# Layer 1's gated activation: one scalar-engine function into PSUM in place of a sigmoid and a vector product

## The chip, the cores and the metric

The kernel runs on one core of a Trainium2 chip. The metric is the device time of one execution in microseconds (us), lower is better. TensorE is called PE here, the weight loads of PE are PEld, VectorE is DVE, ScalarE is ACT, GpSimd is POOL, and SP is the engine that only issues DMAs and waits.

## The reference, cut to what matters

Two layers of a gated cross-attention block with a mixture of experts. The input has 2 x 1024 tokens of width 256. Each layer does `x += tanh(g) * attention(layernorm(x), ctx)` and then `x += tanh(g) * experts(layernorm(x))`. The change touches the experts of layer 1 alone, which send each token to 4 of 8 experts:

```
gate_up = einsum('nd,ejd->nej', x, gate_up_proj) + gate_up_proj_bias   # 2 x 512 wide
gate, up = split(gate_up, 2, axis=-1)
gate = minimum(gate, 7)
up = clip(up, -7, 7)
act = (up + 1.0) * gate * sigmoid(1.702 * gate)
out = einsum('nei,edi->ned', act, down_proj) + down_proj_bias
y = einsum('ned,ne->nd', out, combine)
```

Layer 0's experts (2 of 8 for each token) use `relu` and a hidden width of 1024.

## The kernel before, in words

Each layer has an attention stage over 16 tiles of 128 tokens, which also routes the tokens and scatters their normalised rows into one region of DRAM for each expert, and then an experts stage. The experts stage of layer 1 walks over 71 tiles of 128 rows (layer 0: 39 tiles). Rows of one expert lie in consecutive tiles, and a table made on the chip tells for each tile its expert, its place in DRAM, and whether an expert begins there.

All five engines run the same software pipeline, with semaphores between them; `expert_steps` (line 307) unrolls the steps by eight in a loop, and the order within a step is written out by hand. `h_t` is the tile before `t`, `y_t` the one before that, `n` the next one. In step `s` of layer 1 PE does, in this order:

- the transposes of the first half of the hidden columns of tile `h_t` (line 1453, two 128x128 transposes; they wait for `glu_hid`),
- the second product of tile `y_t` (line 1295, twelve matmuls, and the bias at line 1442),
- a wait for `split_done`, that is for the weights of the expert of `t`,
- the transposes of the other half of `h_t` (line 1453 again),
- the first product of `t` in two halves, each six matmuls of 512 columns (line 1295) and a bias (line 1426), into PSUM banks 1 and 2. Each half holds 256 columns of `gate` and the 256 columns of `up` that go with them,
- the transposes of the rows of tile `n` (line 1287).

DVE first makes `hT_lo` (line 1179) for `h_t`. Then, for each half of tile `t`, it clamps `gate` out of PSUM into `gate_s` in SBUF (line 1195), clamps `up` into `up_s` in SBUF (line 1197), waits for ACT's sigmoid, multiplies `gate_s` by it (line 1202), and makes `hid = (up_s + 1) * gate_s` (line 1208). In the second half `row_low` (line 1162, `xT_lo` of tile `n`) stands ahead of the wait for the sigmoid. ACT copies the result of the second product to `y` (line 777), makes `hT_hi` (line 783), the sigmoid of the first half (line 799), `xT_hi` of the next tile (line 770), and the sigmoid of the second half. All of `gate_s`, `up_s` and `sig_s` are in SBUF.

All products are split in a high and a low part. So when an expert begins, POOL makes the weights of the expert after it ready in the buffer just freed: `split` (line 506) issues a small DMA (line 509), writes `w_hi` (line 512) and `w_lo` (line 516), each one instruction over 128x4096 elements of SBUF, and then loads the next raw weights (line 503). POOL also scatters each finished tile `y` to DRAM (line 644), in the same order of steps: the split that begins with tile `a` comes behind the scatter of tile `a - 1`. In layer 1 the loop does six such splits; the weights for the first two experts are made ahead of it. Counted with the reference's own router, the eight experts of layer 1 have 1, 9, 16, 6, 15, 3, 12 and 7 tiles, and two tiles are empty. In layer 0 they have 4, 3, 6, 2, 7, 3, 4 and 6.

Layer 0 has the same steps, but `hid` is made of one `max` on DVE (line 1187, out of PSUM) and one `Relu` on ACT (line 789, out of PSUM).

Of the kernel before, what the change touches and what calls it, by code (L numbers as in the profile page):

```python
# [24 lines left out]
ALU = mybir.AluOpType  # L25
ACT = mybir.ActivationFunctionType
# [36 lines left out]
def build_program(nc, a):  # L63
    with ExitStack() as ctx:
# [6 lines left out]
        def dram(name, shape, dt=F32):  # L71
# [100 lines left out]
        wkv = probs[:, 1, 0:2 * KD * D].rearrange("p (w k n) -> p w k n", w=2, k=KD)  # L172
        gate_s = probs[:, 1, 0:512]
        up_s = probs[:, 1, 512:1024]
        sig_s = probsT[:, 0:512]
        GH = SC // 2
        hT_hi = sb("hT_hi", [P, WIDE], R32)
        hT_lo = sb("hT_lo", [P, WIDE], R32)
# [65 lines left out]
        rows_loaded = [sem(f"rows_loaded{r}") for r in range(4)]  # L244
        y_scattered = [sem(f"y_scattered{r}") for r in range(8)]
        (y_at_done, mT_ready, mT_hi_done, mT_lo_done, hid_ready, hid_dve, hid_act, gate_done,
         sig_done, up_done, glu_done, glu_hid, hT_ready, hT_hi_done, hT_lo_done, y_ready, y_done) = [
            sem(n) for n in (
                "y_at_done", "mT_ready", "mT_hi_done", "mT_lo_done", "hid_ready", "hid_dve",
                "hid_act", "gate_done", "sig_done", "up_done", "glu_done", "glu_hid", "hT_ready",  # L250
                "hT_hi_done", "hT_lo_done", "y_ready", "y_done")]


        def need(eng, s, count):

            if isinstance(count, int) and count <= 0:
                return
            eng.wait_ge(s, count)
# [83 lines left out]
        for c in range(KD):  # L342
            h = c * HC
            while h < (c + 1) * HC:
                n = min((c + 1) * HC, (h // HPB + 1) * HPB) - h
                pieces.append((c, h, n))
                h += n
        SCORE_BANK, PT_BANK = 2, 5
        full = H // HPB
        rest = H - full * HPB  # L350

# [334 lines left out]
        def _(act):  # L686
# [77 lines left out]
            def experts(l):  # L764
                halves = KH[l] // 4

                def row_part(t):
                    need(act, hid_ready, (t.at + MBASE[l]) * 2)
                    need(act, mT_ready, t.at + MBASE[l] + 1)
                    act.activation(xT_hi[:, :], ps[:, 0, 0:D], ACT.Copy).then_inc(mT_hi_done, 1)  # L770

                def step(j, s):
                    t, n, h_t, y_t = [row_tile(l, j, s, lag) for lag in (0, -1, 1, 2)]
                    if y_t:
                        need(act, y_scattered[y_t.slot8], y_count(l, y_t))
                        need(act, y_ready, y_t.at + (MBASE[l] + 1))
                        act.activation(y[:, y_t.slot8, :], ps[:, 5, 0:D], ACT.Copy  # L777
                                       ).then_inc(y_done, 1)
                    if h_t:

                        for h in range(halves):
                            need(act, hT_ready, h_t.at * halves + (HBASE[l] + h + 1))
                            act.activation(hT_hi[:, h * SC:(h + 1) * SC], ps[:, 3 + h, :],  # L783
                                           ACT.Copy).then_inc(hT_hi_done, 1)
                    if t and l == 0:

                        need(act, hT_ready, t.at * 2)
                        need(act, hid_ready, t.at * 2 + 2)
                        act.activation(hid[:, SC:WIDE], ps[:, 2, :], ACT.Relu
                                       ).then_inc(hid_act, 1)  # L790
                    if t and l == 1:

                        need(act, glu_hid, t.at * 2)
                        for h in range(2):
                            half = slice(h * GH, (h + 1) * GH)
                            if h and n:
                                row_part(n)
                            need(act, gate_done, t.at * 2 + (h + 1))
                            act.activation(sig_s[:, half], gate_s[:, half], ACT.Sigmoid,  # L799
                                           scale=1.702).then_inc(sig_done, 1)  # L800
                    if n and not (t and l == 1):
                        row_part(n)

                act.wait_ge(table_ready, l + 1)
                for e in range(1, E, 2):
                    c = act.value_load(cnt_i[0:1, e:e + 1], min_val=0, max_val=N)
                    act.dma_start(dispatched[l][bass.ds(c + e * REGION, P), :],
                                  zero_rows[:, :]).then_inc(zeros_stored, 16)
                act.wait_ge(below_done, l + 1)
                act.activation(mix[:, :, 0:TOPK[l]], mix[:, :, 0:TOPK[l]], ACT.Exp  # L810
                               ).then_inc(expw_done, 1)
                row_part(Tile(None, 0))
                expert_steps(act, l, step)
# [19 lines left out]
        def _(dve):  # L833
# [318 lines left out]
            def experts(l):  # L1152
                halves = KH[l] // 4

                def place_of(t):
                    return dve.value_load(tab[0:1, PLACE, bass.ds(t.at, 1)], min_val=0,
                                          max_val=E - 1)

                def row_low(t):
                    G = t.at + MBASE[l]  # L1160
                    need(dve, mT_hi_done, G + 1)
                    dve.tensor_tensor(xT_lo[:, :], ps[:, 0, 0:D], xT_hi[:, :].bitcast(F32),  # L1162
                                      ALU.subtract).then_inc(mT_lo_done, 1)

                def keep_places(t, place):


                    gate(dve, y_scattered[t.slot8], y_count(l, t))
                    gate(dve, rows_loaded[t.slot], (t.quad + (uses(l, t.slot) + 1)) * 16)
                    dve.tensor_copy(y_at[:, t.slot8:t.slot8 + 1],  # L1170
                                    xm[:, t.slot, bass.ds(place + D, 1)]).then_inc(y_at_done, 1)

                def step(j, s):
                    t, n, h_t = [row_tile(l, j, s, lag) for lag in (0, -1, 1)]
                    place = place_of(n) if n else None
                    if h_t:
                        for h in range(halves):
                            need(dve, hT_hi_done, h_t.at * halves + (HBASE[l] + h + 1))
                            dve.tensor_tensor(  # L1179
                                hT_lo[:, h * SC:(h + 1) * SC], ps[:, 3 + h, :],  # L1180
                                hT_hi[:, h * SC:(h + 1) * SC].bitcast(F32), ALU.subtract
                            ).then_inc(hT_lo_done, 1)
                    if t and l == 0:

                        need(dve, hT_ready, t.at * 2)
                        need(dve, hid_ready, t.at * 2 + 1)
                        dve.tensor_scalar(hid[:, 0:SC], ps[:, 1, :], 0.0, None, ALU.max
                                          ).then_inc(hid_dve, 1)
                    if t and l == 1:

                        for h in range(2):
                            T = t.at * 2 + h
                            half = slice(h * GH, (h + 1) * GH)
                            need(dve, hid_ready, T + (MBASE[1] * 2 + 1))
                            dve.tensor_scalar(gate_s[:, half], ps[:, 1 + h, 0:GH], 7.0, None,  # L1195
                                              ALU.min).then_inc(gate_done, 1)
                            dve.tensor_scalar(up_s[:, half], ps[:, 1 + h, GH:2 * GH], 7.0, -7.0,
                                              ALU.min, ALU.max).then_inc(up_done, 1)
                            if h and n:
                                row_low(n)  # L1200
                            need(dve, sig_done, T + 1)
                            dve.tensor_tensor(gate_s[:, half], gate_s[:, half],  # L1202
                                              sig_s[:, half], ALU.mult).then_inc(glu_done, 1)
                            if h == 0:

                                need(dve, hT_ready, t.at + HBASE[1])
                            need(dve, glu_done, T + 1)
                            dve.scalar_tensor_tensor(  # L1208
                                out=hid[:, half], in0=up_s[:, half], scalar=1.0,
                                in1=gate_s[:, half], op0=ALU.add, op1=ALU.mult  # L1210
                            ).then_inc(glu_hid, 1)
                    if n:
                        if not (t and l == 1):
                            row_low(n)
                        keep_places(n, place)
                dve.wait_ge(table_ready, l + 1)
                row_low(Tile(None, 0))
                keep_places(Tile(None, 0), place_of(Tile(None, 0)))
                expert_steps(dve, l, step)
# [333 lines left out]
```

## Time and profile before

| | |
|---|---|
| median of 3 runs | 1381.06 us (1378.3 to 1381.27) |
| profiled execution | 1380.08 us, its span 1378.5 us |
| PE busy, PEld busy | 1076.6 us (78%), 936.2 us (68%) |
| DVE busy | 812.1 us (59%) |
| ACT busy | 414.4 us (30%) |
| POOL busy | 529.2 us (38%) |
| mean granted clock of PE | 0.884 of full speed |
| experts stage of layer 1 | from about 820 to 1332 us of the span |

The busy times are sums over stages with different limits; the change lies in one stage, and that stage has to be read by itself, by its timeline and its waits. Times of the rows below are us from the start of the span. A number in square brackets behind a row of a timeline is how long the engine had been idle before it, and what ended that idle time; the engine and line behind "<-" are the releaser.

### The profile page before, as it was taken

Reading aid. Unit: us, or ns where it says so; the run is one execution under the profiler, and the core shown is the slowest. Engines: PE = TensorE matmul, PEld = TensorE weight load, DVE = VectorE, ACT = ScalarE, POOL = GpSimd, SP = SyncE. Lnnn points to the kernel's source line nnn. Section 1 sums busy time; section 2 is a strip of 40 time slices with the busy share of each in tenths; the row PEclk is TensorE's granted clock in tenths of the full one; section 3 lists DMA queues with packets and bytes.
Section 4 is the critical chain, followed back from the end, with each engine's and each line's share of the span. In section 5 each row is a group of like instructions: output and inputs, shape, how many; then the busy total and the mean of one; then the engine's idle time right before and its main releaser. Section 6 shows DMA issues by size and latency. Waiting matters only on the chain.

```text
span 1378.5 us, 29029 instructions
## 1 busy us (share of the span) xinstructions
PE 1076.6 (78%) x6610; PEld 936.2 (68%) x6611; DVE 812.1 (59%) x2157; ACT 414.4 (30%) x910; POOL 529.2 (38%) x631
## 2 busy tenths in 40 slices
PE   1799993499799899648999735979978898689940
PEld 1788882488789799537888624768867776577730
DVE  3468777333223233557778647676777667767645
ACT  0345450133223233114445301323323232223310
POOL 5135446436461653422556634151152313531110
PEclk8799995699989999859899858989999899889985
DMA  7011111513222222231222232121112211221137
GB/s 211 12 32 56 46 44 47 198 36 109 81 91 98 89 97 93 38 107 39 90 90 93 79 102 79 51 84 51 45 43 89 96 46 37 89 100 43 40 111 270
DMA packets 62540, 112.17 MB, mean 81 GB/s; under 512 B 19240, under 2 KB 48424, under 8 KB 60245
## 3 DMA queue, kind: packets, MB, share of 16 engines
q0 software_dynamic: 13424, 64.85, 13.0%
q1 hardware_dynamic: 40932, 38.73, 9.9%
q10 hardware_dynamic: 8064, 7.38, 1.6%
q14 instruction: 91, 0.74, 0.2%
q8 instruction: 29, 0.48, 0.2%
HBM read 72.68 MB, written 38.24 MB: 80 GB/s over the span
## 4 chain that ended last, share of the span: by engine, by line
PE 57%; DVE 22%; issue 6%; ACT 5%; DMA 4%; POOL 4%; SPq 1%; DVEq 1%; POOLq 1%; ACTq 0%
PE ps L1295 37%; PE ps L1453 6%; DVE probs L1208 5%; PE ps L1362 5%; DVE probs L1202 4%; PE ps L1426 2%; DVE probs L1195 2%; PE ps L1287 2%; ACT probsT L799 2%; POOL w_lo L516 2%; DMA x<-attended 2%; PE ps L1319 1%; PE ps L1331 1%; PE ps L1386 1%; PE ps L1442 1%
## 5 line engine op out<-in xcount | busy, mean ns | idle before, releaser
L644 POOL DMA_INDIRECT results<-ysb,y_at x110 | 107.5, 977 | 498.7 <-ACT ysb L777 417.2
L1179 DVE TENSOR_TENSOR hT_lo<-ps,hT_hi 128x512 fp32r<-128x512 f32 x149 | 99.5, 689 | 222.0 <-ACT hT_hi L783 222.0
L1295 PE MATMUL ps<-w_hi,xT_hi 128*128 x440 | 189.7, 431 | 2.9 <-DVE xT_lo L1162 2.9
L1295 PE MATMUL ps<-w_hi,hT_hi 128*128 x596 | 180.7, 303 | 3.6 <-DVE hT_lo L1179 3.5
L1295 PE MATMUL ps<-w_lo,xT_hi 128*128 x440 | 178.6, 406 | 0.0
L1295 PE MATMUL ps<-w_hi,xT_lo 128*128 x440 | 178.0, 404 | 0.0
L1295 PE MATMUL ps<-w_lo,hT_hi 128*128 x596 | 170.5, 286 | 0.0
L1295 PE MATMUL ps<-w_hi,hT_lo 128*128 x596 | 170.3, 286 | 0.0
L1453 PE MATMUL ps<-ident,probs 128*128 128x128 f32 x596 | 103.1, 288 | 85.2 <-DVE probs L1208 60.4
L516 POOL TENSOR_TENSOR w_lo<-raw,w_hi 128x4096 fp32r<-128x4096 f32 x16 | 142.4, 8899 | 5.2 <-POOL w_hi L512 4.2
L1453 PEld LDWEIGHTS ps<-ident,probs 128*128 128x128 f32 x596 | 67.4, 144 | 103.6 <-DVE probs L1208 79.7
L1295 PEld LDWEIGHTS ps<-w_hi,hT_hi 128*128 128x128 f32 x596 | 115.3, 194 | 8.8 <-issue 7.6
L1295 PEld LDWEIGHTS ps<-w_lo,hT_hi 128*128 128x128 f32 x596 | 116.1, 195 | 0.0
L1295 PEld LDWEIGHTS ps<-w_hi,hT_lo 128*128 128x128 f32 x596 | 115.9, 194 | 0.0
L613 POOL DMA_INDIRECT dispatched<-rows,slot_at x96 | 95.8, 998 | 49.1 <-issue 22.4
L1208 DVE SCALAR_TENSOR_TENSOR probs<-probs 128x256 f32<-128x256 f32 x142 | 101.9, 718 | 10.3
L1295 PEld LDWEIGHTS ps<-w_hi,xT_hi 128*128 128x128 f32 x440 | 86.5, 197 | 27.4 <-issue 10.7
L777 ACT ACTIVATE ysb<-ps 128x256 f32<-128x256 f32 x110 | 42.4, 385 | 204.2 <-PE ps L1442 204.2
L799 ACT ACTIVATE probsT<-probs 128x256 f32<-128x256 f32 x142 | 59.4, 418 | 145.3 <-DVE probs L1195 144.8
L783 ACT ACTIVATE hT_hi<-ps 128x512 fp32r<-128x512 f32 x149 | 84.8, 594 | 53.0 <-PE ps L1453 52.8
L1295 PEld LDWEIGHTS ps<-w_hi,xT_lo 128*128 128x128 f32 x440 | 85.7, 195 | 20.6
L1295 PEld LDWEIGHTS ps<-w_lo,xT_hi 128*128 128x128 f32 x440 | 86.4, 196 | 15.6
(188 smaller groups left out, 2296.0 us busy)
## 6 DMA issues: line engine op xcount, KB each, us to landing
raw<-in_weights POOLq DMA_DIRECT2D x17, 2048.0 KB, 8.4
xm<-dispatched SPq DMA_DIRECT2D x110, 132.0 KB, 2.1
raw<-results SPq DMA_DIRECT2D x16, 512.0 KB, 4.5
attended<-x ACTq DMA_DIRECT2D x32, 128.0 KB, 1.7
ysb<-results SPq DMA_DIRECT2D x16, 256.0 KB, 2.8
xt<-in_x SPq DMA_DIRECT2D x16, 128.0 KB, 2.1
x2in<-attended SPq DMA_DIRECT2D x16, 128.0 KB, 2.1
x<-attended SPq DMA_DIRECT2D x16, 128.0 KB, 5.0
```

The source lines that it names most:

```text
L516: pool.tensor_tensor(w_lo[:, slot, :], raw[:, :], w_hi[:, slot, :].bitcast(F32), ALU.subtract).then_inc(split_done, 1)
L613: pool.indirect_dma_start(out=dispatched[l], out_offset=bass.IndirectOffsetOnAxis(ap=slot_at[:, Z.slot, k:k + 1], axis=0), in_=rows[:, Z.s ...
L644: pool.indirect_dma_start(out=results[l], out_offset=bass.IndirectOffsetOnAxis(ap=y_at[:, t.slot8:t.slot8 + 1], axis=0), in_=y[:, t.slot8, ...
L777: act.activation(y[:, y_t.slot8, :], ps[:, 5, 0:D], ACT.Copy).then_inc(y_done, 1)
L783: act.activation(hT_hi[:, h * SC:(h + 1) * SC], ps[:, 3 + h, :], ACT.Copy).then_inc(hT_hi_done, 1)
L799: act.activation(sig_s[:, half], gate_s[:, half], ACT.Sigmoid, scale=1.702).then_inc(sig_done, 1)
L1179: dve.tensor_tensor(hT_lo[:, h * SC:(h + 1) * SC], ps[:, 3 + h, :], hT_hi[:, h * SC:(h + 1) * SC].bitcast(F32), ALU.subtract).then_inc(hT_ ...
L1202: dve.tensor_tensor(gate_s[:, half], gate_s[:, half], sig_s[:, half], ALU.mult).then_inc(glu_done, 1)
L1208: dve.scalar_tensor_tensor(out=hid[:, half], in0=up_s[:, half], scalar=1.0, in1=gate_s[:, half], op0=ALU.add, op1=ALU.mult).then_inc(glu_h ...
L1295: mm = pe.matmul(out, lhs, rhs, start=start and n == 0 and m == 0, stop=stop and n == len(terms) - 1 and m == 2)
L1362: mm = pe.matmul(ps[:, 7, at:at + SPAN * DV], probsT[:, c * P:(c + 1) * P], v_blocks[:, bass.ds(batch, 1), c, :].rearrange("p a n -> p (a ...
L1453: mm = pe.transpose(ps[:, 3 + c // 4, c % 4 * P:(c % 4 + 1) * P], hid[:, c * P:(c + 1) * P], ident[:, :])
```

## The change

`sig_s` and the semaphore `sig_done` go. ACT writes, for each half, `gate * sigmoid(1.702 * gate)` by its function `Gelu_apprx_sigmoid` into PSUM bank 6, which this stage did not use. DVE's product at line 1202 goes, and `hid` is made of `up_s` in SBUF and ACT's result in PSUM. `glu_done` is now counted up by ACT, and DVE waits for `up_done` (its own clamp) as well.

```diff
-        sig_s = probsT[:, 0:512]
+        GLU_BANK = 6
@@ ACT, experts, layer 1
                             need(act, gate_done, t.at * 2 + (h + 1))
-                            act.activation(sig_s[:, half], gate_s[:, half], ACT.Sigmoid,
-                                           scale=1.702).then_inc(sig_done, 1)
+                            act.activation(ps[:, GLU_BANK, half], gate_s[:, half],
+                                           ACT.Gelu_apprx_sigmoid).then_inc(glu_done, 1)
@@ DVE, experts, layer 1
                             if h and n:
                                 row_low(n)
-                            need(dve, sig_done, T + 1)
-                            dve.tensor_tensor(gate_s[:, half], gate_s[:, half],
-                                              sig_s[:, half], ALU.mult).then_inc(glu_done, 1)
                             if h == 0:
                                 need(dve, hT_ready, t.at + HBASE[1])
+                            need(dve, up_done, T + 1)
                             need(dve, glu_done, T + 1)
                             dve.scalar_tensor_tensor(
                                 out=hid[:, half], in0=up_s[:, half], scalar=1.0,
-                                in1=gate_s[:, half], op0=ALU.add, op1=ALU.mult
+                                in1=ps[:, GLU_BANK, half], op0=ALU.add, op1=ALU.mult
                             ).then_inc(glu_hid, 1)
```

## Rows read from the trace of the kernel before

**Rows 1.** Chain of waits from 815 to 1330 us, shares by line.

```profile
by line: PE ps L1295 43.7%; DVE probs L1208 14.2%; DVE probs L1202 9.6%; PE ps L1453 9.2%; DVE probs L1195 6.3%; ACT probsT L799 5.8%; PE ps L1426 3.6%; issue 3.4%; PE ps L1442 1.6%; DMA results<-ysb,y_at 0.5%; DVE xT_lo L1162 0.5%; DMA dis
```

**Rows 2.** Timeline of one undisturbed tile: start us, us, engine, line, operation [idle before].

```profile
1002.06 0.42 ACT L799 ACTIVATE probsT<-probs 128x256 f32<-128x256 f32 x1 [1.57 <-DVE probs L1195]
...
1002.51 0.43 DVE L1202 TENSOR_TENSOR probs<-probs,probsT 128x256 f32<-128x256 f32 x1 [0.15 <-ACT probsT L799]
...
1003.04 0.38 PE L1287 MATMUL ps<-ident,xm 128*128 128x128 f32 x2
1003.05 0.43 DVE L1208 SCALAR_TENSOR_TENSOR probs<-probs 128x256 f32<-128x256 f32 x1
...
1003.53 0.20 PEld L1453 LDWEIGHTS ps<-ident,probs 128*128 128x128 f32 x2 [0.35 <-DVE probs L1208]
...
1004.83 0.42 DVE L1208 SCALAR_TENSOR_TENSOR probs<-probs 128x256 f32<-128x256 f32 x1
...
1005.38 0.38 PE L1453 MATMUL ps<-ident,probs 128*128 128x128 f32 x2
...
1005.71 0.49 PE L1295 MATMUL ps<-w_hi,xT_hi 128*128 x1
```

**Rows 3.** Timelines of POOL and DVE at one split; PEld's waits, 840 to 1225 us.

```profile
909.57 3.66 POOL L512 TENSOR_SCALAR w_hi<-raw 128x4096 fp32r<-128x4096 f32 x1
913.51 8.80 POOL L516 TENSOR_TENSOR w_lo<-raw,w_hi 128x4096 fp32r<-128x4096 f32 x1 [0.28 <-POOL w_hi L512]
...
912.57 0.92 DVE L1202 TENSOR_TENSOR probs<-probs,probsT 128x256 f32<-128x256 f32 x1 [0.15 <-ACT probsT L799]
913.61 8.98 DVE L1208 SCALAR_TENSOR_TENSOR probs<-probs 128x256 f32<-128x256 f32 x1
...
PEld ps L1453 <- DVE probs L1208: 75.5, 56, 12.4
```

**Rows 4.** ACT's timeline at line 777, layer 1: first tile, two, last but one.

```profile
835.60 0.39 ACT L777 ACTIVATE ysb<-ps 128x256 f32<-128x256 f32 x1 [1.50 <-PE ps L1442]
...
963.58 0.39 ACT L777 ACTIVATE ysb<-ps 128x256 f32<-128x256 f32 x1 [1.52 <-PE ps L1442]
...
1011.80 0.39 ACT L777 ACTIVATE ysb<-ps 128x256 f32<-128x256 f32 x1 [1.52 <-PE ps L1442]
...
1323.62 0.39 ACT L777 ACTIVATE ysb<-ps 128x256 f32<-128x256 f32 x1 [1.50 <-PE ps L1442]
```

**Rows 5.** Line 1179 (ns min/median/max); layer 0: line 777's timeline, POOL's groups 480 to 560.

```profile
L1179 DVE TENSOR_TENSOR hT_lo<-ps,hT_hi x149: 678/691/693, 266.3 to 1324.5; 128x512 fp32r<-128x512 f32 x149
...
485.20 0.39 ACT L777 ACTIVATE ysb<-ps 128x256 f32<-128x256 f32 x1 [2.39 <-PE ps L1442]
...
558.51 0.39 ACT L777 ACTIVATE ysb<-ps 128x256 f32<-128x256 f32 x1 [2.34 <-PE ps L1442]
...
L516 POOL TENSOR_TENSOR w_lo<-raw,w_hi 128x4096 fp32r<-128x4096 f32 x2 | 18.1, 9051 | 0.6 <-POOL w_hi L512 0.6
```

**Rows 6.** Timelines: a wait for a split in layer 0, and the fifth split of layer 1.

```profile
371.76 0.38 ACT L777 ACTIVATE ysb<-ps 128x256 f32<-128x256 f32 x1 [2.39 <-PE ps L1442]
382.24 1.97 PE L1453 MATMUL ps<-ident,probs 128*128 128x128 f32 x8 [10.58 <-POOL w_lo L516]
391.66 0.39 ACT L777 ACTIVATE ysb<-ps 128x256 f32<-128x256 f32 x1 [2.40 <-PE ps L1442]
...
1159.88 0.39 ACT L777 ACTIVATE ysb<-ps 128x256 f32<-128x256 f32 x1 [1.38 <-PE ps L1442]
...
1168.84 8.80 POOL L516 TENSOR_TENSOR w_lo<-raw,w_hi 128x4096 fp32r<-128x4096 f32 x1 [0.28 <-POOL w_hi L512]
```

**Rows 7.** DVE's groups: line, operation, tiles, shape, count, busy us, mean ns.

```profile
L1032 DVE SCALAR_TENSOR_TENSOR x<-ps,tgates,xg 128x256 f32<-128x256 f32 x32 | 15.3, 479 | 16.0 <-PE ps L1331 15.9
```

**Rows 8.** ACT's groups: both loads of a function table in the kernel.

```profile
L690 ACT ACT_TABLE_LOAD x1 | 1.3, 1283 | 1.3 <-PEq L1546 1.3
L799 ACT ACT_TABLE_LOAD x1 | 1.3, 1283 | 0.0
```

More of the change, by code:

```diff
@@ L246, in build_program @@
         (y_at_done, mT_ready, mT_hi_done, mT_lo_done, hid_ready, hid_dve, hid_act, gate_done,
-         sig_done, up_done, glu_done, glu_hid, hT_ready, hT_hi_done, hT_lo_done, y_ready, y_done) = [
+         up_done, glu_done, glu_hid, hT_ready, hT_hi_done, hT_lo_done, y_ready, y_done) = [
             sem(n) for n in (
                 "y_at_done", "mT_ready", "mT_hi_done", "mT_lo_done", "hid_ready", "hid_dve",
-                "hid_act", "gate_done", "sig_done", "up_done", "glu_done", "glu_hid", "hT_ready",
+                "hid_act", "gate_done", "up_done", "glu_done", "glu_hid", "hT_ready",
                 "hT_hi_done", "hT_lo_done", "y_ready", "y_done")]
```

## The prediction

> **What bounds the kernel now.** I read the chain of waits of the whole stage first, then the timeline of one undisturbed tile, then the stretch around one split of weights, and last the starts of one instruction that runs once a tile, to see how long tiles take.
>
> The chain of waits between 815 and 1330 us is mostly PE's products, but 14.2% of it is line 1208 and 9.6% line 1202, together 123 us of DVE [rows 1]. Both are 256-column operations that normally take 0.43 us. The stage has two regimes, and in each DVE delays PE in another way.
>
> In an undisturbed tile PE is nearly always busy. It issues the row transposes at 1003.04 and could go on with the hidden transposes at once, but these start only at 1003.53, behind line 1208, which ran from 1003.05 to 1003.48; PEld was idle for 0.35 us [rows 2]. That wait is the end of the chain clamp, sigmoid, product, `hid`. The other half's `hid` (1004.83 to 1005.25) is done just ahead of PE's need at 1005.38 [rows 2].
>
> At a split both lines stand still. Line 1202 takes 0.92 us and ends when POOL's `w_hi` ends (909.57 plus 3.66 is 913.23); line 1208 starts at 913.61, just behind the start of `w_lo` at 913.51, and takes 8.98 us in place of 0.43, to 922.59; `w_lo` ends at 922.31 [rows 3]. PEld's longest wait for line 1208 is 12.4 us [rows 3]. So DVE's operations with two inputs in SBUF stand while POOL's tensor instruction reads SBUF. DVE operations with one input in PSUM don't: the slowest of 149 of line 1179 took 693 ns against a median of 691, though thirteen splits fell into the two stages [rows 5].
>
> **What the stalls cost.** Line 777 runs once a tile. Its starts at 963.58 and 1011.80 are eight tiles apart: 6.03 us a tile. From the first (835.60) to the seventieth (1323.62) there are 69 periods in 488.02 us; 69 times 6.03 is 416.1, and 71.9 us are left over [rows 4]. The other undisturbed tiles make up under 1 us of it, so the six splits cost 71 us, nearly 12 us each. That is more than the 9 us of one long stall, because PE restarts slowly behind it.
>
> **The change part by part.** *Line 1202 goes.* It is DVE work of 0.43 us, twice a tile [rows 2]. In an undisturbed tile, line 1208 of the first half can start where line 1202 started, at 1002.51, and end at 1002.94 in place of 1003.48. PE then comes from the row transposes with no wait. How much that gives is not the 0.35 us of PEld's idle time but PE's own gap: from 1003.04 to 1003.53 are 0.49 us for two transposes that need 0.2 to 0.3. So 0.2 to 0.3 us a tile; and at 1005.38 to 1005.71 [rows 2] there is 0.33 us for the same two, of which up to 0.1 may go too, since PE's sequencer is released earlier. From below: nothing, if PE's sequencer and not the array sets the pace. I take 0.24 of 0 to 0.36 us a tile, nearest to the gap that the rows show: for 70 tiles 17 us, of 0 to 25.
>
> *What is late next.* In the first half `hid` is then about 0.3 us ahead of PE. In the second half DVE's `xT_lo` stands between, and `hid` would start some 0.4 us sooner than now while PE needs it 0.24 sooner; it stays ahead. PE's own work is the bound of the tile.
>
> *The stalls at the splits go.* The remaining line 1208 reads `up_s` from SBUF and the other input from PSUM, as line 1179 does. No DVE instruction of the stage then has two inputs in SBUF. How does the stage run with splits that nobody stands behind? Layer 0 shows it, where DVE reads PSUM in each of its tensor operations. From 485.20 to 558.51 ten tiles take 73.31 us, 7.33 a tile, and two `w_lo` run within them [rows 5]. They cost nothing. So 71 us go, unless something else then waits for the split.
>
> That something is PE's wait for `split_done`. The split for the next expert begins one scatter behind the start of the present one, and its `w_lo` ends at 1177.64 (1168.84 and 8.80), 17.8 us after line 777 at 1159.88 [rows 6]. An expert of n tiles leaves n - 1 periods for it; at 5.8 us a tile n = 3 gives 11.6 us and PE waits 6.2; n = 6 gives 29 us. Of the experts before which a split is made in this stage (9, 16, 6, 15, 3 and 12 tiles), only the one with 3 is too short. Layer 0 prices such a wait: an expert of two tiles made PE wait 10.58 us, and the tile took 19.90 us in place of 7.33, so 12.57, 2.0 more than the wait itself [rows 6]. I take 6.2 and 2.0 as 8 us (bounds 6 and 10; before, this wait was hidden in the stall), and 0.5 us for restarts elsewhere.
>
> *ACT's function and its target.* No row shows this function, nor ACT writing PSUM. The nearest row is the sigmoid itself, 0.42 us with the same input [rows 2]. The new instruction would have to take 0.3 us more before it delays PE in either half, so I cost it at 0, with bounds from -0.1 to 0.3 us each, which stays hidden. *DVE reading PSUM as second input:* line 1032, the same operation with a PSUM input and one scalar per partition more, takes 479 ns against 425 [rows 7]. So at most 0.05 us, also hidden. *The wait for `up_done`* is on DVE's own clamp, which starts at about 0.34 us behind line 1195 and is over before ACT's result is there; behind it DVE has nothing that could go first. No DMA is moved.
>
> **Sum**, against the profiled execution's 1380.08 us (0.07% under the median 1381.06): 1380.1 - 71 + 8.5 - 17 = 1300.6, so 1301 us.
>
> A rule for the same rows stands in the Trainium skill, page "SBUF — State Buffer", section "Who interferes with whom": a DVE instruction with two SBUF inputs contends with a GpSimd instruction that reads SBUF, while one with at most one SBUF input, outside the two-port modes, does not. The rows show it for line 1179's kind of operation only; the rule speaks of inputs and not of operations, and by it line 1208 is freed too. Were the operation itself the cause, rival A below would hold.
>
> **The rivals.**
>
> *A. The stall moves to line 1208 instead of going.* What blocks is then the kind of operation and not its second input: all stalls seen are of `tensor_tensor` and of `scalar_tensor_tensor`, and no row shows the latter with a PSUM input during a split. Against it: a `tensor_tensor` with a PSUM input isn't blocked [rows 5]. The stall ends with POOL's instruction, whoever waits, so all 71 us stay and only the 17 go: 1363 us.
>
> *B. The splits are freed, but a tile stays at 6.03 us,* because PE's sequencer or the new instruction's latency takes the place of line 1202. Then 1380.1 - 71 + 8.5 = 1318 us. For it: small "issue" gaps in the chain, 3.4% of it [rows 1]. Against it: PE's gap in the middle of the tile is named for line 1208.
>
> *C. Slower: the function table.* The kernel loads a table twice, for line 690 and for line 799, 1.283 us each, and ACT's copies run under both [rows 8]. If the new function's table lacks the copy, ACT reloads four times a tile, as copies and the function alternate: 5.13 us. With two functions at 0.42 and three copies of at least 0.39 us, ACT then needs 7.1 us a tile, over PE's 5.8. The deciding point is three loads a tile, where ACT's 5.9 us pass PE's. At 7.1 us the stage takes 1.1 us times 70 longer than now, less the stalls: 1380 - 71 + 77 = 1386 us. If the loads aren't hidden in waits, 5.13 us come on top of each tile's 5.8, 4.9 more than now: 1652. The middle is 1520 us. Both tables seen hold the copy, which speaks against it; the new function's table isn't in the trace.
>
> The Trainium skill, page "ScalarE: Activation LUTs", section "Table sets: the hidden batching unit", says that cheap functions, copy among them, are in every set as filler. By that alone C could not happen, and the sum above would stand as it is.
>
> **How the numbers follow.** Forecast 0.80, A 0.05, B 0.11, C 0.03; and 0.01 that the program does not do what it says. A measurement of this kernel tells a change from none at about 0.2%, 2.8 us. All but C are faster by far more; so faster 0.96, same 0.01, slower 0.03. The likeliest case's own range comes from its terms: 25 and 6 gives 1291, 0 to 5 and 10 gives 1318. Below that only a tile faster than I can see in PE's gaps, or less throttling; I set the end at 1288. Above, B's 1318 with some wait left at each split (1 us for each of the six) gives 1324. Range 1288 to 1324.
>
> **What would show it.** Right: line 1208 with a maximum near its median in the profile after, no tile period over 7 us in layer 1 but one, of about 14 us, whose wait is named `w_lo` L516, in front of the expert after the short one; PE's wait for line 1208 in undisturbed tiles gone, and 5.7 to 5.9 us from one line 777 to the next; one table load before the new function. Wrong: long line 1208s (A); periods of 6.0 (B); many table loads (C); or a second kind of wait on `w_lo` or on POOL's late scatters, which the stalls of before had hidden.

## The result, and the profile after

| | before | after |
|---|---|---|
| median | 1380.48 us (4 runs) | 1286.45 us (1284.68 to 1289.65, 4 runs) |
| profiled execution, span | 1380.08, 1378.5 us | 1287.42, 1285.8 us |
| DVE busy | 812.1 us | 700.9 us |
| mean granted clock of PE | 0.884 | 0.893 |
| line 777's first to seventieth start in layer 1 | 488.02 us | 392.47 us |

The ratio is 0.9324, with a 95% interval of 0.9301 to 0.9347. The forecast was faster, 1301 us with a range of 1288 to 1324. The measured median lies 1.5 us below that range, so the forecast missed.

In the kernel after, line 1206 is what line 1208 was, line 1293 is line 1295, line 1285 is 1287, line 1451 is 1453, and line 1440 is 1442. The source view of line 1206, with minimum, median and maximum in ns, answers to [rows 3]:

```profile
L1206 DVE SCALAR_TENSOR_TENSOR probs<-probs,ps x142: 408/420/423, 827.8 to 1228.3; 128x256 f32<-128x256 f32 x142
```

The slowest of 142 took 423 ns, where one before took 9064. No stall of line 1206 is left. An undisturbed tile, from the timeline (start us, us, engine, line), answers to [rows 2]:

```profile
960.74 0.42 DVE L1206 SCALAR_TENSOR_TENSOR probs<-probs,ps 128x256 f32<-128x256 f32 x1 [0.20 <-ACT ps L799]
...
961.21 0.38 PE L1285 MATMUL ps<-ident,xm 128*128 128x128 f32 x2
...
961.43 0.38 PE L1451 MATMUL ps<-ident,probs 128*128 128x128 f32 x2
961.57 0.36 PE L1293 MATMUL ps<-w_hi,hT_hi 128*128 x1
...
962.41 0.41 DVE L1206 SCALAR_TENSOR_TENSOR probs<-probs,ps 128x256 f32<-128x256 f32 x1
...
963.19 0.38 PE L1451 MATMUL ps<-ident,probs 128*128 128x128 f32 x2
963.33 0.48 PE L1293 MATMUL ps<-w_hi,xT_hi 128*128 x1
```

One more row of the kernel before belongs beside the gap behind the first pair of hidden transposes, which began at 1003.53 [rows 2]:

```profile
1003.73 0.38 PE L1295 MATMUL ps<-w_hi,hT_hi 128*128 x1
```

Look at three gaps of PE, each taken from start to start. From the row transposes to the first hidden transposes there are now 0.22 us (961.21 to 961.43) where there were 0.49. From those to the next product there are 0.14 (961.43 to 961.57) where there were 0.20. And from the second pair of hidden transposes to the next first product there are 0.14 us (963.19 to 963.33) where there were 0.33. Together that is 0.52 of the 0.54 us by which a tile got shorter.

The starts of line 777, from ACT's timeline, answer to [rows 4] and [rows 6]:

```profile
837.01 0.39 ACT L777 ACTIVATE ysb<-ps 128x256 f32<-128x256 f32 x1 [1.17 <-PE ps L1440]
...
930.50 0.39 ACT L777 ACTIVATE ysb<-ps 128x256 f32<-128x256 f32 x1 [1.17 <-PE ps L1440]
...
974.41 0.39 ACT L777 ACTIVATE ysb<-ps 128x256 f32<-128x256 f32 x1 [1.17 <-PE ps L1440]
...
1089.76 0.39 ACT L777 ACTIVATE ysb<-ps 128x256 f32<-128x256 f32 x1 [1.15 <-PE ps L1440]
...
1100.70 0.38 ACT L777 ACTIVATE ysb<-ps 128x256 f32<-128x256 f32 x1 [1.16 <-PE ps L1440]
1118.88 0.39 ACT L777 ACTIVATE ysb<-ps 128x256 f32<-128x256 f32 x1 [1.10 <-PE ps L1440]
...
1229.48 0.39 ACT L777 ACTIVATE ysb<-ps 128x256 f32<-128x256 f32 x1 [1.27 <-PE ps L1440]
```

Eight tiles take 43.91 us (930.50 to 974.41), 5.49 each. Of the first 69 periods one alone is over 5.8 us: 18.18 us, behind 1100.70. The 392.47 us are 69 times 5.49, which is 378.8, and 13.7 us more, nearly all in that tile. So of the 95.5 us by which these periods got shorter, 37.3 come from shorter tiles (69 times 0.54) and 58.2 from the splits (71.9 less 13.7). Outside these 69 periods the kernel after is 2.9 us longer (837.01 against 835.60 at the first line 777, and 1.45 us behind the last); why is not shown, and repeated runs of the kernel before differ by as much (1378.3 to 1381.27).

The remaining wait, from the waits between 830 and 1250 us (us in total, times, longest):

```profile
PE ps L1451 <- POOL w_lo L516: 10.6, 1, 10.6
```

**PE's clock.** Of each row below read the window in front and the third number from the end, the granted clock of PE as a share of full speed; 0.50 is the lower of its two levels, 1.2 GHz in place of 2.4. The kernel before, with two rows of PE's timeline:

```profile
963.00:1012.00 49.00, 48.06 (x272) 39.30 (x271) 33.37 (x90) 16.96 (x41) 7.67 (x8) 1.00 0.15 44
922.60:928.50 5.90, 5.85 (x22) 5.31 (x23) 2.51 (x7) 1.38 (x3) 2.60 (x3) 0.50 0.70 236
...
922.65 0.69 PE L1453 MATMUL ps<-ident,probs 128*128 128x128 f32 x2 [9.18 <-DVE probs L1208]
...
928.86 0.39 PE L1426 MATMUL ps<-w_bias,ones_r 128*128 x1
```

The kernel after:

```profile
930.00:974.40 44.40, 44.40 (x271) 38.80 (x270) 27.18 (x72) 15.41 (x40) 8.65 (x9) 1.00 0.17 52
1111.20:1115.30 4.10, 4.10 (x11) 3.21 (x12) 0.98 (x2) 0.60 (x1) 1.67 (x2) 0.50 0.49 118
```

Undisturbed tiles ran at full clock in both kernels, so the shorter tile is not a matter of the clock. The splits are in part. Behind the stall of 9.2 us in [rows 3] PE went on at 0.50: from the hidden transposes (922.65) to the bias of the first half (928.86) it took 6.21 us, and 3.68 for the same instructions one tile earlier (907.55 to 911.23). These 2.5 us are what the prediction called "PE restarts slowly"; they went together with the stall. The one wait of 10.6 us in the kernel after has the same tail: the 4.35 us behind it (1111.20 to 1115.55) hold work that takes 2.33 in the next tile (1118.68 to 1121.01).

### The profile page after: what moved, and what is told of

It reads as the page before. It is cut to its first block, busy times and chain, and to the rows that moved or that the text cites. A ratio compares the mean times of both kernels' runs of the same rounds, so it can differ in the third digit from the quotient of the medians.

```text
span 1285.8 us, 28958 instructions
## 1 busy us (share of the span) xinstructions
PE 1037.5 (81%) x6610; PEld 925.0 (72%) x6611; DVE 700.9 (55%) x2015; ACT 402.0 (31%) x910; POOL 530.7 (41%) x631
## 4 chain that ended last, share of the span: by engine, by line
PE 69%; DVE 11%; issue 5%; POOL 5%; DMA 4%; ACT 3%; SPq 1%; POOLq 1%; DVEq 1%; ACTq 0%
PE ps L1293 45%; PE ps L1360 5%; PE ps L1451 5%; PE ps L1424 4%; PE ps L1285 4%; POOL w_lo L516 3%; DMA x<-attended 2%; PE ps L1317 1%; PE ps L1384 1%; POOL w_hi L512 1%; PE ps L1329 1%; DVE xT_lo L1039 1%; PE ps L1440 1%; DVE key_lo L866 1%; DVE xt L904 1%
## 5 line engine op out<-in xcount | busy, mean ns | idle before, releaser
L1293 PE MATMUL ps<-w_hi,xT_hi 128*128 x440 | 186.6, 424 | 2.9 <-DVE xT_lo L1162 2.9
L1293 PE MATMUL ps<-w_hi,hT_hi 128*128 x596 | 177.6, 298 | 3.5 <-DVE hT_lo L1179 3.5
L1451 PE MATMUL ps<-ident,probs 128*128 128x128 f32 x596 | 96.9, 277 | 29.8 <-POOL w_lo L516 28.6
L1451 PEld LDWEIGHTS ps<-ident,probs 128*128 128x128 f32 x596 | 70.7, 143 | 31.6 <-POOL w_lo L516 18.5
L594 POOL TENSOR_TENSOR rs<-mv,eps_col 128x1 f32<-128x1 f32 x64 | 12.2, 191 | 188.6 <-DVE mv L1079 179.8
L1162 DVE TENSOR_TENSOR xT_lo<-ps,xT_hi 128x256 fp32r<-128x256 f32 x110 | 46.1, 419 | 80.4 <-ACT xT_hi L770 80.4
```

The costliest lines, as they stand in the source:

```text
L1293: mm = pe.matmul(out, lhs, rhs, start=start and n == 0 and m == 0, stop=stop and n == len(terms) - 1 and m == 2)
L1451: mm = pe.transpose(ps[:, 3 + c // 4, c % 4 * P:(c % 4 + 1) * P], hid[:, c * P:(c + 1) * P], ident[:, :])
```

## The experiments

**Which part of the change does which.** Theory: two gains that have little to do with each other. A DVE operation less makes `hid` ready sooner in every tile, and the PSUM operand frees DVE from POOL at the splits. Rivals: both come from the operand, or both from the missing operation. Two kernels do one part each.

The kernel before was run again beside each group of kernels below; its median there was 1381.82 or 1381.83 us, and the ratios are to that.

*The function to SBUF; the product stays removed:*

```diff
-                            act.activation(ps[:, GLU_BANK, half], gate_s[:, half],
+                            act.activation(glu_s[:, half], gate_s[:, half],
...
-                                in1=ps[:, GLU_BANK, half], op0=ALU.add, op1=ALU.mult
+                                in1=glu_s[:, half], op0=ALU.add, op1=ALU.mult
```

> The changed kernel, but ACT writes its function to SBUF and not to PSUM, so that the last DVE operation of each half has two SBUF inputs again; the product stays removed. Theory (operand frees DVE from POOL, fewer operations shorten the tile; two separate gains): the 9 us stalls come back on that one operation at all six splits (maximum 9.0 us), tile period between splits stays near 5.49 us, time 1286 + 58 = 1344 us. Rival (the stalls went because a DVE operation went): no stalls, 1286 us. Rival (what blocks is the kind of operation, whatever its operands): the changed kernel would not have been free of it; already excluded by its trace.

Measured: 1336.01 us, ratio 0.9649 (0.9615 to 0.9683). The timelines of DVE and of POOL at the second split:

```profile
901.95 3.64 POOL L513 TENSOR_SCALAR w_hi<-raw 128x4096 fp32r<-128x4096 f32 x1
905.87 8.86 POOL L517 TENSOR_TENSOR w_lo<-raw,w_hi 128x4096 fp32r<-128x4096 f32 x1 [0.28 <-POOL w_hi L513]
```

```profile
904.30 1.56 DVE L1207 SCALAR_TENSOR_TENSOR probs<-probs,probsT 128x256 f32<-128x256 f32 x1 [0.23 <-ACT probsT L800]
905.79 0.41 DVE L1196 TENSOR_SCALAR probs<-ps 128x256 f32<-128x256 f32 x1
906.12 0.41 DVE L1198 TENSOR_SCALAR probs<-ps 128x256 f32<-128x256 f32 x1
906.45 0.41 DVE L1163 TENSOR_TENSOR xT_lo<-ps,xT_hi 128x256 fp32r<-128x256 f32 x1
906.78 8.23 DVE L1207 SCALAR_TENSOR_TENSOR probs<-probs,probsT 128x256 f32<-128x256 f32 x1
```

The operation with two SBUF inputs ends 0.27 us behind `w_hi` the first time (905.86 against 905.59) and 0.28 behind `w_lo` the second (915.01 against 914.73). Between them, with `w_lo` already running, three operations with a PSUM input take their usual 0.41 us. The stalls are back, the longest of line 1207 with 8.2 us, and most tiles between splits take 5.46 to 5.49 us. The 69 periods sum to 443.50 us, 51.0 more than after, and the time is 49.6 us more. The expected 1344 was 8 us high because I put the full 71.9 us of stalls in; with shorter tiles 64.7 are left (443.50 less 69 times 5.49).

*Sigmoid and product both kept, but in PSUM:*

```diff
-                            act.activation(sig_s[:, half], gate_s[:, half], ACT.Sigmoid,
+                            act.activation(ps[:, SIG_BANK, half], gate_s[:, half], ACT.Sigmoid,
...
-                            dve.tensor_tensor(gate_s[:, half], gate_s[:, half],
-                                              sig_s[:, half], ALU.mult).then_inc(glu_done, 1)
+                            dve.tensor_tensor(ps[:, GLU_BANK, half], gate_s[:, half],
+                                              ps[:, SIG_BANK, half], ALU.mult).then_inc(glu_done, 1)
...
-                                in1=gate_s[:, half], op0=ALU.add, op1=ALU.mult
+                                in1=ps[:, GLU_BANK, half], op0=ALU.add, op1=ALU.mult
```

> The kernel before, with sigmoid and DVE product both kept, but the sigmoid in PSUM bank 6 and the product in bank 7, so that no DVE operation has two SBUF inputs. Theory: no stalls of DVE (maximum of both operations under 0.5 us), tile period as before, 6.03 us, one tile with a wait of PE for w_lo of some 6 us; 1286 + 37 (69 tiles at 0.54 us) - 5 = 1318 us. Rival (the shorter tile comes from PSUM operands or from the missing stalls, not from one operation less): period 5.5 us and 1286 us.

Measured: 1317.73 us, ratio 0.9534 (0.9513 to 0.9555). The source views of both DVE operations, and the waits:

```profile
L1202 DVE TENSOR_TENSOR ps<-probs,ps x142: 418/428/430, 824.8 to 1256.1; 128x256 f32<-128x256 f32 x142
...
L1208 DVE SCALAR_TENSOR_TENSOR probs<-probs,ps x142: 420/421/423, 825.4 to 1256.5; 128x256 f32<-128x256 f32 x142
...
PE ps L1453 <- POOL w_lo L516: 6.0, 1, 6.0
```

No stall, with as many operations as before. Leaving out the one tile with the wait (13.86 us), the other 68 periods sum to 408.78 us, 6.01 each. So the theory holds in both directions: the operand is worth 64 us alone, and the missing operation 46 alone. Together they give 94 and not 110. Two causes can be read off: the shorter chain saves 7.2 us at stalled splits (71.9 less 64.7) and nothing at freed ones, and the wait for `w_lo` costs 12.7 us in the kernel after and 7.9 here (13.86 less 6.01). They make 12 of the 16 us; the rest lies outside the 69 periods or between executions.

**Why 0.54 us a tile and not 0.24.** One more DVE operation in one of the halves puts back one of the two that the change removed:

```diff
+                            bank = GLU_BANK
+                            if h == 0:                      # h == 1 in the second kernel
+                                bank = RELAY_BANK
+                                dve.tensor_scalar(ps[:, RELAY_BANK, half], ps[:, GLU_BANK, half],
+                                                  1.0, None, ALU.mult).then_inc(relayed, 1)
+                                need(dve, relayed, t.at + 1)
...
-                                in1=ps[:, GLU_BANK, half], op0=ALU.add, op1=ALU.mult
+                                in1=ps[:, bank, half], op0=ALU.add, op1=ALU.mult
```

> The changed kernel with one more DVE operation (a multiply by 1.0 from PSUM bank 6 to bank 7, about 0.42 us and a wait) ahead of hid in the first half of each tile only. Theory (the tile period hangs on when hid of each half is ready for PE): the first half's hid is 0.27 us ahead of PE in the changed kernel, so 0.5 us more delays PE by 0.25 to 0.35 us a tile: period 5.75 to 5.85, time 1303 to 1311 us. Rival (period set by something else): 5.49 us and 1286 us.

> The same additional DVE operation in the second half of each tile only. Theory: the second half's hid is 0.37 us ahead of PE, so 0.5 us more gives 0.13 to 0.25 us a tile: period 5.62 to 5.75, time 1295 to 1304 us; with the run before it the two add up to the 0.54 us that the change took from the tile. Rival (all of the gain is the first half's, the second was never late in the kernel before): 5.49 us and 1286 us.

Measured: 1310.58 us, ratio 0.9481 (0.9459 to 0.9504), with the operation in the first half; 1309.17 us, ratio 0.9468 (0.9443 to 0.9493), in the second. Without the one long tile the mean period is 5.90 us in both, 0.39 more than the 5.50 of the kernel after by the same count. The timeline of the second:

```profile
1174.04 0.28 PE L1447 MATMUL ps<-w_bias,ones_r 128*128 x1
...
1174.32 0.44 PE L1458 MATMUL ps<-ident,probs 128*128 128x128 f32 x2
...
1174.71 0.49 PE L1300 MATMUL ps<-w_hi,xT_hi 128*128 x1
```

From the bias of the second product to the transposes there are 0.28 us, and 0.39 from there to the next first product, where a tile of the kernel after has 0.12 and 0.14 (963.07, 963.19, 963.33). The second half's `hid` ends at 1174.26 there, 0.06 us ahead of the transposes. So it matters as much as the first's. I had expected 0.25 to 0.35 us for the first and 0.13 to 0.25 for the second. The two don't add up: 0.78 against the 0.51 of the kernel with sigmoid and product in PSUM, which has an operation more in both halves. A PE that is late by the first half reaches the second half's transposes later, and finds `hid` less late: in that kernel the median gaps around the second pair are 0.12 and 0.32 us, in this one 0.27 and 0.39.

The kernel before shows the same from tile to tile. In 34 of its 54 tiles that no split touches the gap behind the second pair is 0.32 us or more, as in [rows 2], where `hid` was done 0.13 us ahead. In 13 it is 0.15 or less, as here, where `hid` was done 0.33 us ahead (969.09 against 969.42):

```profile
968.67 0.42 DVE L1208 SCALAR_TENSOR_TENSOR probs<-probs 128x256 f32<-128x256 f32 x1
...
969.42 0.38 PE L1453 MATMUL ps<-ident,probs 128*128 128x128 f32 x2
969.56 0.48 PE L1295 MATMUL ps<-w_hi,xT_hi 128*128 x1
```

In these 13 tiles the gap behind the first pair is 0.41 us (or 0.40) in place of 0.20; why is not shown. On the mean of the undisturbed tiles the three gaps were 0.49, 0.27 and 0.27 us and are 0.22, 0.16 and 0.14 in the kernel after, 0.51 less together.

**Why the one wait is 10.6 us and not 6.2.** POOL's timeline in the kernel after, from the fourth split to the fifth, with some of the scatters:

```profile
1022.24 9.03 POOL L516 TENSOR_TENSOR w_lo<-raw,w_hi 128x4096 fp32r<-128x4096 f32 x1 [0.28 <-POOL w_hi L512]
...
1041.78 0.98 POOL L644 DMA_INDIRECT results<-ysb,y_at  x1 [7.72 <-issue]
...
1086.79 0.96 POOL L644 DMA_INDIRECT results<-ysb,y_at  x1 [2.62 <-issue]
...
1094.51 0.96 POOL L644 DMA_INDIRECT results<-ysb,y_at  x1 [2.63 <-issue]
1097.74 0.59 POOL L509 DMA_DIRECT2D w_bias<-split_bias  x1 [2.27 <-issue]
```

POOL does eleven scatters in the 45 us from 1041.78 to 1086.79, one in 4.1 us, where a tile takes 5.49. It is catching up with what two splits held back: the last scatter ahead of the fourth (1014.31) was still 5.7 us late from the third, and between the first two scatters behind the fourth lie 7.7 us of "issue", which the kernel before has too and whose cause is not shown. 63 us behind the fourth split POOL isn't done: the scatter at 1094.51 belongs to the tile whose line 777 started at 1089.76, 4.75 us before, where the free rhythm has 1.2 (1159.88 to 1161.08 in the kernel before). So the fifth split starts 7.98 us behind line 777; before, 4.43. These 3.55 us, and 0.66 because two periods are now 10.94 us and not 11.6, turn the forecast's 6.2 into 10.4. Three kernels, each on top of the one ahead of it, shorten the split and bring it forward. In layer 1 a quarter of the columns that are split is read by no product:

```diff
-                                split(slot, nxt)
+                                split(slot, nxt, WCOLS if l == 0 else W2AT + KH[1] * D)
```

> The changed kernel, but in layer 1 POOL splits only the 3072 of 4096 columns of each expert's weights that the layer's products read (columns 2048 to 3072 hold the second weights of 4 chunks, the last 1024 are not read there). In the changed kernel PE waits 10.6 us for w_lo once, ahead of the expert behind the three-tile one, and that split began 7.98 us behind line 777's start of the tile before it, against 4.43 in the kernel before. Theory (POOL still has scatters to catch up from the split before, 75 us earlier, because a tile now takes 5.5 us and POOL needs about 4): w_hi and w_lo are 3.1 us shorter together, and as the arrears shrink by as much, the split also begins 3 us sooner; the wait falls to 4 to 5 us, the time to 1279 to 1280 us. Rival (the late beginning has another cause and stays at 8 us): the wait falls by 3.1 to 7.5 us, 1283 us.

Measured: 1274.23 us, ratio 0.9213 (0.9197 to 0.9228). POOL's timeline at the fifth split, and the wait:

```profile
1086.41 0.96 POOL L645 DMA_INDIRECT results<-ysb,y_at  x1 [4.50 <-ACT ysb L778]
1089.64 0.58 POOL L509 DMA_DIRECT2D w_bias<-split_bias  x1 [2.27 <-issue]
1090.26 2.79 POOL L512 TENSOR_SCALAR w_hi<-raw 128x3072 fp32r<-128x3072 f32 x1
1093.33 6.74 POOL L516 TENSOR_TENSOR w_lo<-raw,w_hi 128x3072 fp32r<-128x3072 f32 x1 [0.28 <-POOL w_hi L512]
...
PE ps L1452 <- POOL w_lo L516: 4.1, 1, 4.1
```

The scatter is released by ACT again and not late. The split starts 4.43 us behind line 777 (1085.21), and the wait is 4.1 us: 3.55 us sooner and 3.0 us shorter, as the theory has it, so the arrears were the cause. The 69 periods sum to 385.76 us, 6.7 less, as expected. The time fell by 12 us; the first line 777 of layer 1 also came 4.8 us sooner (832.24). Of that 3.3 us lie between the layers, where there is one more short split and what it stalls is told below; 1.3 lie ahead of the end of layer 0, where both kernels do the same work.

*Flags read ahead of the wait for the scatter* (the four `value_load`s move up, in both layers):

> As the run before it, and POOL reads the table's flags for a split ahead of its wait for the tile to scatter, in both layers. Theory (the 2.3 us between the scatter and the split's first DMA are those reads): where POOL isn't in arrears, splits begin 2.3 us sooner, the one wait of layer 1 falls to 2 us and the three of layer 0 by 2 us each; 1270 to 1272 us. Rival (the 2.3 us belong to the scatter or to the branch): no different from the run before it.

Measured: 1265.10 us, ratio 0.9159 (0.9142 to 0.9176). The wait of layer 1 is 1.9 us, and the three of layer 0 fell from 17.9 to 10.9 us together, 7 us where 6 were expected. They didn't fall evenly: the three long tiles got 2.2, 1.6 and 4.1 us shorter, and why is not shown. The time was 5 to 7 us lower than expected, as the run before already was.

*The split ahead of the scatter:*

> As the run before it, and POOL does the split ahead of the scatter of the tile that it waited for, in both layers. Theory: the split begins another 1.0 us or more sooner (the scatter's busy time), and PE's waits at split_done shrink by as much, four waits: 3 to 6 us less, 1265 to 1269 us. Rival (a scatter that comes 11 to 14 us later holds something up: the ring of eight tiles, or the results needed after the last tile): not faster than the run before it.

Measured: 1263.64 us (1258.27 to 1266.31), ratio 0.9142 (0.9122 to 0.9162). PE's waits are 1.2 us in layer 1 and 8.8 in layer 0. They fell by 2.8 us, a little less than expected, but the median by only 1.5, and the intervals of the last two overlap: not told apart. Part of the gain is lost again at PE's clock: the last period of layer 0 takes 7.17 us, most of it at a granted clock of 0.50, where the run before has 5.89 us at 1.00.

**The same stall in another place.** DVE's timeline of the kernel after, between the layers, and POOL's:

```profile
580.60 0.80 DVE L866 TENSOR_TENSOR key_hi<-kT_hi,head_mask 128x616 fp32r<-128x616 f32 x1
581.31 9.40 DVE L866 TENSOR_TENSOR key_lo<-kT_lo,head_mask 128x616 fp32r<-128x616 f32 x1
```

```profile
581.07 8.99 POOL L516 TENSOR_TENSOR w_lo<-raw,w_hi 128x4096 fp32r<-128x4096 f32 x1 [0.84 <-DMA w_bias<-split_bias]
```

The first `key_lo` has two SBUF inputs and stands for the length of `w_lo`. With the short split the stall falls on the cast to `kT_hi` instead. The last kernel puts `kT_hi` and `kT_lo` in PSUM:

```diff
+            kT_hi, kT_lo = [ps[:, 5 + i, 0:S] for i in range(2)]
...
-                        dve.tensor_copy(kT_hi[:, :], kT[:, :]).then_inc(kT_hi_done, 1)
+                        dve.tensor_copy(kT_hi.bitcast(R32), kT[:, :]).then_inc(kT_hi_done, 1)
...
-                        dve.tensor_tensor(kT_lo[:, :], kT[:, :], kT_hi[:, :].bitcast(F32),
+                        dve.tensor_tensor(kT_lo, kT[:, :], kT_hi,
```

> As e7_split_first, and the split key of the keys stage (kT_hi and kT_lo of lines 861 and 863, 77 columns) is put in PSUM, so that between the layers no DVE operation of the keys has two SBUF inputs, nor is the cast from SBUF to SBUF. In the changed kernel the first key_lo of layer 1 (two SBUF inputs) takes 9.40 us in place of 0.80 beside POOL's w_lo; in e7_split_first it is the cast (one SBUF input, SBUF output) that takes 2.44 and 6.33 us in place of 0.20. Theory: the stall in the keys goes, v_blocks (still two SBUF inputs) then waits for w_lo's end, and the attention of layer 1 starts 6 us sooner: 1257 to 1258 us. Rival (the cast's time is its own wait for something else, such as PE): it stays long, no gain.

> The same kernel as e7_split_first, on the same chip as e8_keys_psum, for the comparison: 1258 to 1266 us as in its first runs.

Measured on one chip: 1255.71 us (1251.04 to 1257.96), ratio 0.9074 (0.9049 to 0.9099), against 1262.09 us (1260.16 to 1263.75), ratio 0.9127 (0.9110 to 0.9144). DVE's timeline without and with the edit:

```profile
573.62 6.33 DVE L861 CAST kT_hi<-kT 128x77 fp32r<-128x77 f32 x1
...
586.22 1.56 DVE L876 TENSOR_TENSOR v_blocks<-flat_v,block_mask 128x170 f32<-128x170 f32 x6
```

```profile
570.20 0.24 DVE L861 CAST ps<-kT 128x77 fp32r<-128x77 f32 x1
...
571.47 0.79 DVE L868 TENSOR_TENSOR key_lo<-ps,head_mask 128x616 fp32r<-128x616 f32 x1
...
577.56 2.18 DVE L876 TENSOR_TENSOR v_blocks<-flat_v,block_mask 128x170 f32<-128x170 f32 x6 [0.70 <-DMA flat_v<-flat_values]
```

All of the keys' operations run at their usual length. From the last `ysb` copy of layer 0 (565.95 and 564.74 us) to the end of `v_blocks` there are 21.8 us without the edit and 15.0 with it. That is 6.8 us, and the medians differ by 6.4, as forecast. `v_blocks`, still with two SBUF inputs, waits for `w_lo` (2.18 us in place of 1.56). Single executions can't be compared so closely: in the profiled one of the first run of the kernel without the edit (1258.27 us), which has the same stall of 6.33 us, PE's granted clock from 628 to 688 us was 1.00, where it was 0.89 in the same stretch of the other two, and from the end of layer 0 the experts of layer 1 began 5.7 us sooner than in the second run of that kernel. This is the fastest of all kernels run, 31 us under the changed kernel.

## Why the prediction was wrong

The direction, both mechanisms and the one remaining wait were right; the size of two terms was off, and the first took the time out of the range. The two errors have opposite signs: with the tile term alone wrong the time would have been 1280 us, and the wait and the 2.9 us outside the periods brought it back to within 1.5 us of the range. That part is luck.

- **The step that failed: "I take 0.24 of 0 to 0.36 us a tile".** It was 0.54, beyond its own upper bound: 37.3 us where the sum had 17. Two judgements in it were wrong. "Two transposes that need 0.2 to 0.3" us: that is right for the first gap, which went from 0.49 to 0.22, but behind a pair of transposes the next product starts after 0.14 us, as the kernel after shows, so each pair had hidden more idle time than I allowed. And "the other half's `hid` is done just ahead of PE's need": it was done 0.13 us ahead, which I took for on time with "up to 0.1" more to gain. In the tile that the prediction read, the second half was worth 0.19 (0.33 to 0.14), and the first pair 0.27 in the gap ahead of it and 0.06 behind it (0.20 to 0.14). On the mean of the undisturbed tiles it is 0.13 for the second half and 0.28 and 0.10 for the first; the gap behind the first pair stood in no term of the sum. For the gap behind the second pair the profile names no releaser. That it hangs on `hid` is shown by the kernel with the operation in the second half, where it is 0.39.
- **The wait for `split_done`: 8 us with bounds of 6 and 10.** It was 12.7 (18.18 less 5.49): 10.6 of wait and 2.1 behind it. The 2.1 were forecast, from layer 0, as 2.0; the traces show PE at a granted clock of 0.50 behind the wait in both places (from 380 to 386 us in layer 0 of the kernel before). The wait was not. I took the start of the split relative to line 777 from the kernel before. There, the stalls gave POOL time to catch up with its scatters. With tiles of 5.49 us it was still 3.55 us behind, 63 us after the last split. The short split, which removed the arrears and was itself 3 us shorter, brought the wait to 4.1 us. I had named "a second kind of wait ... on POOL's late scatters" as a sign of error, without a price.
- **The stalls go: 71 us.** Right: 71.9 went. The kernel with the sigmoid and the product in PSUM shows that the operand does it, and the one with the function in SBUF shows it from the other side. Rival A (the kind of operation blocks) is refuted by the operation itself, `scalar_tensor_tensor` with a PSUM input beside `w_lo`, at most 423 ns. The rule of the Trainium skill's page "SBUF — State Buffer", section "Who interferes with whom", held.
- **Function and target cost nothing.** Right, and the sign was favourable: line 799 takes 388 ns at the median where the sigmoid to SBUF took 418. The sigmoid to PSUM takes 389, and the new function to SBUF 417, so it is the target and not the function. The Trainium skill's page "ScalarE: Activation LUTs", section "Step-by-step: what each stage is for", has ACT's writes to PSUM as the faster ones; these runs agree, by 29 ns for either function.
- **The table.** One load of 1283 ns at line 799, as before; rival C did not occur.
- **Against the sum** (the stalls of 71.9 count in full, and all of the 13.7 us behind the 69 periods of 5.49 as wait and remainders): 1300.6, less 20.3 (tiles), less 0.9 (stalls), plus 5.2 (wait and remainders), plus 2.9 outside the 69 periods gives 1287.5; the profiled execution took 1287.42.
- **Rival B** forecast 1318 us for freed splits with tiles of 6.03 us. The kernel with both operations in PSUM is just this case: 1317.73 us. The terms for the splits were sound; the one for the tile was not.

## What to carry to other kernels

Where POOL runs long tensor instructions, look for DVE operations whose longest is many times their median, and give each of them an input or an output in PSUM. Count with such a stall what PE loses behind it at the lower clock, here 2.5 us on 9. When a wait in front of PE goes, price it by PE's own starts on both sides of every instruction that the late engine releases, over several tiles, and count one that is released only 0.1 us ahead as late. A queue that was just fast enough beside a stalled pipeline may be too slow beside a free one: work out its time for one step against the new step, not the old one.

## What the runs showed of the hardware

- DVE stands still with one SBUF input as well, if it casts from SBUF to SBUF: 77 columns took 6.33 us beside POOL's `w_lo`, ending with it, and 0.24 us with the output in PSUM. The Trainium skill's page "SBUF — State Buffer", section "Who interferes with whom", says that copies and casts can take the shared port pair in their two-port modes; the trace shows the stall, and an undisturbed cast of 0.20 us to SBUF against 0.24 to PSUM; the mode itself is in no row.
- POOL has a shortest step of its own. A scatter and the flags of the next tile take 3.6 us at least (1083.20 to 1086.79 in the kernel after), and 4.1 us on the mean of eleven. At 5.49 us a tile, one split of 13.6 us (the second, `w_lo` to 906.71) held the scatters up until 953.72, 47 us; behind the third and the fourth, 38 us apart, they were still late when the fifth began.
- PE ran at half its clock behind a stand of 9.2 us for 5.9 us, and behind one of 10.6 us for 4.1 us. Each time that cost 2.0 to 2.5 us on top of the stand.
